# Inverse width transform of a spectral layer in one product of 40 weight columns instead of two of 32

## The chip, the cores and the metric

One NeuronCore of a Trainium2 chip runs the whole program, in fp32. The metric is the device time of one execution in microseconds (us). Three runs of the kernel before gave 2072.54, 2073.12 and 2073.96 us, median 2073.12 us. About 0.2% of that, 4.15 us, is what a measurement of this kernel can tell from no change.

## The reference, cut to what matters

64 images of 64x64 pixels go through a lift to 32 channels, four spectral layers, a small head, and then (not touched here) an attention-like scan and a gated feed-forward part.

```python
def _spectral_conv(x, w):                     # x: 64 images, 32 channels, 64 x 64
    x_ft = jnp.fft.rfft2(x, norm='ortho')
    out = jnp.einsum('bixy,ioxy->boxy', x_ft[:, :, :20, :20], w)
    out_ft = zeros(B, 32, H, W // 2 + 1).at[:, :, :20, :20].set(out)
    return jnp.fft.irfft2(out_ft, s=(H, W), norm='ortho')

for sw, cw, cb in four layers:
    x1 = _spectral_conv(x, sw)
    x2 = jnp.einsum('bchw,oc->bohw', x, cw) + cb
    x = gelu(x1 + x2)
```

The inverse transform is done as two products. For a pair of images, output channel and height mode, the width transform takes the 20 complex width modes Y to z = sum over kw of Y * exp(+i...), real and imaginary part, at 64 pixels of w. The height transform then takes z to real pixels.

## The kernel before, in words

Each of the four layers has a front, a back (not after the last) and a mixing of the modes with the layer's weights. The front is a loop of 32 iterations, each with two images (one pair). Every engine runs its own instruction stream with a hardware loop; semaphores order them, and nothing but the written order and the waits decides the schedule.

An iteration i of the front, in the order in which TensorE runs it (`pe_front`, L429):

1. `pe_inverse_w` (L371): waits until both halves of `yt` (the modes of the pair, width modes on the partitions) are there, then 128 products. Each takes 32 weight columns of `yt` and streams a table `g_w` of 64 columns through them; for each channel o, half of the height modes e, image b there are two, r = 0 for the real part and r = 1 for the imaginary part, with the same `yt` columns and different halves of the table. The results fill four PSUM banks, `SLOT[0]` and `SLOT[1]`, in two halves of 64 products.
2. `pe_conv` (L394): 16 products of the pointwise convolution over the pixels of the pair, from the one buffer `xt_in` (a part of z_buf). It waits for the load of that buffer (`load_conv`, L472, on SP's queue, 1 MB in layers 1 to 3 and 4 x 24 KB in layer 0), and the load of the next pair waits for the end of this step (`pe_cv`).
3. `pe_turn_modes` (L345) of pair i+1: 10 transposes of `t_in` into `SLOT[0]`.
4. `pe_inverse_h` (L409): 64 products that add the height transform to the convolution's sums in the banks of ps_p.

Around it: `inverse_w_out` (L387) copies the result of step 1 from PSUM to z_px, three of the four banks on DVE and the last on ACT. `modes_out` (L361) copies the transposed modes of pair i+1 to `yt`, image 0 on DVE and image 1 on ACT, two copies each. `cut_modes` (L335) on POOL cuts the modes of pair i+2 out of the array `modes` into `t_in`, one copy of 128x400. ACT also applies GELU to the four banks (L458) and issues the store of the pair's 1 MB result (L461).

In PSUM the real and imaginary part of a mode stand at partitions 64b + 32r, and `g_h2` has its rows at the same places.

Instruction counts in the trace are of TensorE's records: each fp32 matmul leaves two of PE and two of weight loads (PEld), each transpose one of each.

## Time and profile before

| | |
|---|---|
| median of three runs | 2073.12 us |
| the profiled execution | 2079.28 us |
| its span, first to last instruction | 2077.3 us |
| PE busy | 1749.5 us (84% of the span) |
| PEld busy | 1373.5 us (66%) |
| DVE busy | 995.9 us (48%) |
| ACT busy | 968.1 us (47%) |
| POOL busy | 322.8 us (16%) |
| DMA moved | 395.62 MB, mean 190 GB/s |
| mean granted TensorE clock | 0.946 of full speed |

The span lies 2.0 us under the profiled execution's time, and that time lies 6.2 us (0.3%) over the median of the three runs. The engines' shares are averages over very different stages: the four fronts take about 210 us each, the backs about 165 us each, and the last quarter is the tail, in which the change has no part.

### The profile page before, as it was taken

What the parts mean: (1) busy time and instruction counts of PE and PEld (TensorE: products, weight loads), DVE (VectorE), ACT (ScalarE), POOL (GpSimd) and SP (SyncE); (2) the same over time, 40 slices, a digit from 0 to 9 for tenths busy, and PEclk for the clock granted to TensorE, in tenths of its full rate; (3) what the DMA queues carried; (4) which work ended last, traced back from release to release, by engine and by line L of the source; (5) the groups of instructions that cost most, each with busy time, mean ns of one, the idle gap of its engine ahead of it and who ended that gap; (6) DMA issues with size and microseconds to landing.
All of it is one profiled execution on the core that took longest, in us unless ns stands there. A gap on an engine that the chain in (4) does not pass through costs nothing.

```text
span 2077.3 us, 180908 instructions
## 1 busy us (share of the span) xinstructions
PE 1749.5 (84%) x84186; PEld 1373.5 (66%) x84186; DVE 995.9 (48%) x1445; ACT 968.1 (47%) x1828; POOL 322.8 (16%) x265
## 2 busy tenths in 40 slices
PE   5899989998999799899997998999866665777685
PEld 5688878997777699877777998777633331222232
DVE  2444434554444355544443554444300007999748
ACT  1455544444555344445553444555577764222222
POOL 6011142001111500011115000111100001444100
PEclk8899998999999899999998999999999997999898
DMA  5444464674888756678886663888844430000000
GB/s 113 112 177 177 177 233 180 234 245 183 313 313 315 272 203 242 174 265 316 311 316 228 240 235 147 313 312 311 328 157 163 166 126 0 0 0 0 0 0 20
DMA packets 92560, 395.62 MB, mean 190 GB/s; under 512 B 29776, under 2 KB 46288, under 8 KB 46544
## 3 DMA queue, kind: packets, MB, share of 16 engines
q1 hardware_dynamic: 74064, 260.43, 36.8%
q10 hardware_dynamic: 18432, 134.23, 15.8%
q8 instruction: 54, 0.88, 0.2%
q14 instruction: 10, 0.08, 0.0%
HBM read 256.21 MB, written 138.41 MB: 190 GB/s over the span
## 4 chain that ended last, share of the span: by engine, by line
PE 57%; DMA 18%; DVE 12%; issue 7%; ACT 4%; POOL 0%; SPq 0%; DVEq 0%; ACTq 0%; POOLq 0%
PE ps_p L120 26%; PE ps_q L120 20%; DMA z_buf<-xt_scratch 16%; DVE z_buf L934 5%; PE ps_q L515 3%; PE ps_p L515 3%; DVE px_buf L931 2%; DMA px_buf<-xt_scratch 2%; PE ps_q L357 1%; ACT px_buf L690 1%; ACT g_b L690 1%; PE ps_p L846 1%; PE ps_p L808 1%; DVE h_t L698 1%; PE ps_q L149 1%
## 5 line engine op out<-in xcount | busy, mean ns | idle before, releaser
L391 DVE COPY z_buf<-ps_q 128x512 f32<-128x512 f32 x384 | 248.5, 688 | 348.9 <-PE ps_q L120 348.9
L120 PE MATMUL ps_q<-tabs,yt 40*32 40x64 f32 x32768 | 352.5, 228 | 28.3 <-issue 9.3
L120 PEld LDWEIGHTS ps_q<-tabs,yt 40*32 40x32 f32 x32768 | 334.4, 105 | 43.0 <-issue 42.9
L343 POOL COPY t_in<-modes 128x400 f32 (+1 forms) x132 | 119.0, 902 | 1231.1 <-PE ps_q L357 729.9
L458 ACT ACTIVATE px_buf<-ps_p 128x512 f32<-128x512 f32 x512 | 264.3, 603 | 94.8 <-PE ps_p L120 94.8
L120 PE MATMUL ps_p<-tabs,z_buf 64*64 64x64 f32 x16384 | 271.4, 221 | 0.0
L120 PEld LDWEIGHTS ps_p<-tabs,z_buf 64*64 64x64 f32 x16384 | 253.8, 136 | 8.8
L367 DVE COPY yt<-ps_q 40x320 f32<-40x320 f32 x264 | 127.6, 483 | 152.6 <-PE ps_q L357 150.8
L367 ACT COPY yt<-ps_q 40x320 f32<-40x320 f32 x264 | 111.3, 422 | 169.8 <-PE ps_q L357 168.3
L120 PE MATMUL ps_p<-z_buf,conv_w 32*32 32x512 f32 (+1 forms) x4096 | 151.0, 612 | 21.9 <-DMA z_buf<-xt_scratch 19.4
L391 ACT COPY z_buf<-ps_q 128x512 f32<-128x512 f32 x128 | 74.9, 585 | 175.7 <-PE ps_q L120 175.7
L120 PE MATMUL ps_p<-tabs,px_buf 64*64 64x40 f32 (+1 forms) x8448 | 143.4, 232 | 7.1 <-issue 7.1
L120 PEld LDWEIGHTS ps_p<-tabs,px_buf 64*64 64x64 f32 (+1 forms) x8448 | 137.8, 142 | 8.8 <-issue 8.4
L120 PE MATMUL ps_q<-tabs,h_w 64*64 64x40 f32 x7680 | 123.5, 227 | 11.0 <-issue 11.0
L357 PEld LDWEIGHTS ps_q<-tabs,t_in 64*128 64x128 f32 x1320 | 52.1, 140 | 119.0 <-issue 119.0
L120 PEld LDWEIGHTS ps_q<-tabs,h_w 64*64 64x64 f32 x7680 | 117.4, 135 | 14.6 <-issue 11.3
L120 PE MATMUL ps_p<-px_buf,fc 128*32 128x128 f32 (+1 forms) x1536 | 68.3, 390 | 48.6 <-ACT px_buf L690 28.2
L934 DVE TENSOR_TENSOR_SCAN z_buf<-px_buf 128x1024 f32<-128x1024 f32 x32 | 108.5, 3390 | 1.1
L698 DVE TENSOR_SCALAR h_t<-ps_p,h_bias 128x128 f32 (+1 forms) x32 | 11.2, 350 | 201.3 <-PE ps_p L120 201.3
L769 PE MATMUL ps_p<-modes,w_raw 128*128 128x512 f32 x128 | 68.2, 683 | 38.2 <-DVE px_buf L939 26.3
L1091 ACT ACTIVATE px_buf<-px_buf,w_raw 128x1008 f32<-128x1008 f32 x32 | 36.4, 1136 | 134.4 <-DVE px_buf L939 125.2
L120 PE MATMUL ps_q<-tabs,px_buf 64*64 64x40 f32 x4608 | 85.0, 236 | 16.6 <-issue 9.2
(208 smaller groups left out, 2270.0 us busy)
## 6 DMA issues: line engine op xcount, KB each, us to landing
px_buf<-xt_scratch SPq DMA_DIRECT2D x134, 1024.0 KB, 5.0
xt_scratch<-px_buf ACTq DMA_DIRECT2D x128, 1024.0 KB, 4.4
z_buf<-xt_scratch SPq DMA_DIRECT2D x96, 1024.0 KB, 5.1
w_raw<-in_sw SPq DMA_DIRECT2D x16, 400.0 KB, 10.4
px_buf<-in_x SPq DMA_DIRECT2D x4, 768.0 KB, 8.4
z_buf<-xr_scratch SPq DMA_DIRECT2D x128, 24.0 KB
xr_scratch<-z_buf SPq DMA_DIRECT2D x2, 768.0 KB, 8.3
xr_scratch<-g_b SPq DMA_DIRECT2D x2, 768.0 KB, 9.0
```

Of the source, the lines that this page charges most:

```text
L120: return pe.matmul(*a, skip_group_check=True, **k)
L343: nc.gpsimd.tensor_copy(dst, src).then_inc(s["t_in_ready"], 1)
L357: last = pe.transpose(SLOT[0][r][:, 64 * k:64 * k + 64], t_in[rows, 128 * k:128 * k + 128], ident[rows, rows])
L367: last = copy(dst[:, :, 0:KEPT].rearrange("p o (r x) -> p o r x", r=2), src[:, 16 * e:16 * e + 16, :, 0:KEPT // 2])
L391: return copy(z_px.rearrange("p (w o) -> p w o", o=CH)[:, :, c:c + 8], SLOT[half][e].rearrange("p (w o) -> p w o", o=8))
L458: nc.scalar.activation(xt_new[p][:, 512 * bank:512 * bank + 512], P_BANK[bank], ACT.Gelu).then_inc(s["x_ready"], 1)
L515: last = pe.transpose(dst, xt_b[p][rows, c:c + 128], ident[rows, rows])
L690: nc.scalar.activation(g_fc[p][:, c:c + 512], (Q_BANK, P_BANK)[dh][a], ACT.Gelu, bias=fc1_b[:, 0:1]).then_inc(s["f_act"], 1)
L769: last = pe.matmul(BANK[4 * h + 2 * m + k], bc_w[:, w:w + 128], u_c[:, 1024 * h + 512 * k:1024 * h + 512 * k + 512], start=True, stop=True)
L931: V.tensor_tensor(scan_in[:, r], du[:, r], src[:, :], ALU.mult).then_inc(s["bu_done"], 1)
L934: V.tensor_tensor_scan(scan_h[:, r], decay[:, r], scan_in[:, r], 0.0, ALU.mult, ALU.add).then_inc(s["scan_done"], 1)
L1091: A.activation(dst, src, ACT.Exp, scale=now[:, 0:1]).then_inc(s["decay_ready"], 1)
```

## The change

The real and the imaginary part come out of one product. A second copy of the modes, multiplied by i, is transposed as well, so that `yt` has for each channel 40 columns on 40 partitions: 20 height modes of Y, then 20 of iY. One product of 40 weight columns with the table's first 64 columns then gives the real part at 20 partitions and the imaginary part at the next 20.

```diff
@@ cut_modes, on POOL @@
-            dst = t_in[:, 0:640].rearrange("p (k b m) -> p k b m", b=2, m=64)[:, :, :, 0:40]
-            src = modes_s[:, :, :, image].rearrange("p k m b -> p k b m")
-            nc.gpsimd.tensor_copy(dst, src).then_inc(s["t_in_ready"], 1)
+            turned = t_in[:, :].rearrange("p (v k b r m) -> p v k b r m", v=2, k=KXI, b=2, r=2)[:, :, :, :, :, 0:KEPT]
+            src = modes_s[:, :, :, image].rearrange("p k (m r) b -> p k b r m", r=2)
+            for r in range(2):
+                nc.gpsimd.tensor_copy(turned[:, 0, :, :, r], src[:, :, :, r]).then_inc(s["t_in_ready"], 1)
+            nc.gpsimd.tensor_copy(turned[:, 1, :, :, 0], src[:, :, :, 1]).then_inc(s["t_in_ready"], 1)
+            pool.wait_ge(s["t_in_ready"], 4 * (TURNS * l + i) + 1)
+            pool.sem_inc(s["pool_waited"], 1)
+            nc.gpsimd.tensor_scalar(turned[:, 1, :, :, 1], turned[:, 0, :, :, 0], -1.0, None, ALU.mult).then_inc(
+                s["t_in_ready"], 1)
@@ pe_turn_modes @@
-            pe.wait_ge(s["t_in_ready"], TURNS * l + i + 1)
+            pe.wait_ge(s["t_in_ready"], 4 * (TURNS * l + i + 1))
...
-                pe.wait_ge(s["z_dve"], 2 * PAIRS * l + 2 * i - 1)
+                pe.wait_ge(s["z_dve"], 2 * PAIRS * l + 2 * i)
+                pe.wait_ge(s["z_act"], PAIRS * l + i)
             settle(pe)
-            for k in range(KXI):
-                for r in range(2):
-                    rows = slice(64 * r, 64 * r + 64)
-                    last = pe.transpose(SLOT[0][r][:, 64 * k:64 * k + 64], t_in[rows, 128 * k:128 * k + 128],
-                                        ident[rows, rows])
+            for v in range(2):
+                for k in range(KXI):
+                    for r in range(2):
+                        rows, c = slice(64 * r, 64 * r + 64), 640 * v + 128 * k
+                        last = pe.transpose(SLOT[v][r][:, 64 * k:64 * k + 64], t_in[rows, c:c + 128],
+                                            ident[rows, rows])
@@ modes_out, on DVE and ACT @@
-            for e in range(2):
-                src = ps_q[64 * b:64 * b + 40, 0:1024].rearrange("p (r x o) -> p o r x", r=2, o=CH)
-                dst = yt[64 * e:64 * e + 40, 512 * b:512 * b + 512].rearrange("p (o x) -> p o x", x=32)
-                last = copy(dst[:, :, 0:KEPT].rearrange("p o (r x) -> p o r x", r=2),
-                            src[:, 16 * e:16 * e + 16, :, 0:KEPT // 2])
+            for v in range(2):
+                src = ps_q[64 * b:64 * b + 64, 1024 * v:1024 * v + 1024].rearrange("p (r x o) -> p o r x", r=2, o=CH)
+                for e in range(2):
+                    dst = yt[64 * e:64 * e + 64, 640 * b:640 * b + 640].rearrange("p (o v x) -> p o v x", v=2, x=KEPT)
+                    last = copy(dst[:, :, v].rearrange("p o (r x) -> p o r x", r=2),
+                                src[:, 16 * e:16 * e + 16, :, 0:KEPT // 2])
@@ pe_inverse_w @@
-                            for r in range(2):
-                                to, c = 64 * b + 32 * r, 512 * b + 32 * (8 * half + o)
-                                last = mm(pe, SLOT[half][e][to:to + 32, o:o + 505:8],
-                                          yt[64 * e:64 * e + 40, c:c + 32],
-                                          g_w[(l + 1) % 2][64 * e:64 * e + 40, 64 * r:64 * r + 64], start=True, stop=True)
+                            c = 640 * b + 40 * (8 * half + o)
+                            last = mm(pe, SLOT[half][e][64 * b:64 * b + 40, o:o + 505:8], yt[64 * e:64 * e + 64, c:c + 40],
+                                      g_w[(l + 1) % 2][64 * e:64 * e + 64, 0:64], start=True, stop=True)
@@ pe_inverse_h @@
-                                      z_px[64 * b:64 * b + 64, 32 * w:32 * w + 64], g_h2[64 * b:64 * b + 64, :],
+                                      z_px[64 * b:64 * b + 40, 32 * w:32 * w + 64], g_h2[64 * b:64 * b + 40, :],
```

The tables `g_w` and `g_h2` get their rows at the new places; the counts that other steps compare `t_in_ready` with are multiplied by four. Nothing else differs.

TensorE's loop of the front. `ps_q<-tabs,yt` is `pe_inverse_w`, `ps_p<-z_buf,conv_w` `pe_conv`, `ps_q<-tabs,t_in` `pe_turn_modes`, `ps_p<-tabs,z_buf` `pe_inverse_h`; ISA and REGISTER_ALU rows are waits and counters. Before:

```order
L120 MATMUL ps_q<-tabs,yt 32x64 x128
L396 ISA
L400 REGISTER_ALU
L120 MATMUL ps_p<-z_buf,conv_w 32x512 x16
L347 REGISTER_ALU
L352 ISA
L357 MATMUL ps_q<-tabs,t_in 128x64 x10
L412 ISA
L120 MATMUL ps_p<-tabs,z_buf 64x64 x32
```

The same loop after the change:

```order
L120 MATMUL ps_q<-tabs,yt 40x64 x64
L403 ISA
L407 REGISTER_ALU
L120 MATMUL ps_p<-z_buf,conv_w 32x512 x16
L353 ISA
L358 REGISTER_ALU
L365 MATMUL ps_q<-tabs,t_in 128x64 x20
L419 ISA
L120 MATMUL ps_p<-tabs,z_buf 64x64 x32
```

The 128 products become 64 with wider weights, and the 10 transposes become 20; the order of the steps stays.

POOL's loop over the pairs, which cuts the modes out, before:

```order
L343 ISA
L343 COPY t_in<-modes 128x10x40
L1246 REGISTER_ALU
L1246 COMPARE_AND_BRANCH
L343 COPY t_in<-modes 128x10x40
```

and after the change:

```order
L344 ISA
L344 COPY t_in<-modes 128x10x20
L345 COPY t_in<-modes 128x10x20
L346 ISA
L348 TENSOR_SCALAR t_in<-t_in 128x10x20
L1253 REGISTER_ALU
L1253 COMPARE_AND_BRANCH
```

One copy of 400 elements per partition becomes three copies (two of L344, one of L345) and one multiplication of 200 each, the last behind a wait for the first.

## Rows read from the trace of the kernel before

**Rows 1.** Windows of layer 0's front and layer 1's front: busy time by engine, clock, DMA
```profile
core 0: us, PE busy (x) PEld busy (x) DVE busy (x) ACT busy (x) POOL busy (x), PEclk, DMA share, GB/s
97.00:290.00 193.00, 188.66 (x12670) 154.70 (x12662) 86.23 (x148) 103.83 (x208) 26.28 (x29) 1.00 0.45 175
498.00:694.00 196.00, 186.22 (x12539) 152.86 (x12524) 85.86 (x148) 102.23 (x206) 30.13 (x32) 1.00 0.85 315
```
**Rows 2.** Chain that ended last, by line: layer 0 150:164, then layer 1 595:625
```profile
by line: PE ps_q L120 46.0%; PE ps_p L120 45.6%; PE ps_q L357 6.5%; issue 2.1%
...
by line: DMA z_buf<-xt_scratch 51.4%; PE ps_p L120 31.8%; PE ps_q L120 10.3%; issue 3.1%; PE ps_q L357 3.0%; SPq L476 0.7%
```
**Rows 3.** Timeline of one iteration in layer 0
```profile
152.48 1.15 PE L120 MATMUL ps_p<-z_buf,conv_w 3*32 3x512 f32 x32
153.56 0.53 PE L357 MATMUL ps_q<-tabs,t_in 64*128 64x64 f32 x10
154.02 2.10 PE L120 MATMUL ps_p<-tabs,z_buf 64*64 64x64 f32 x128
154.13 0.98 DVE L367 COPY yt<-ps_q 40x320 f32<-40x320 f32 x2 [0.92 <-PE ps_q L357]
155.72 2.06 ACT L458 ACTIVATE px_buf<-ps_p 128x512 f32<-128x512 f32 x4 [0.73 <-PE ps_p L120]
156.25 2.72 PE L120 MATMUL ps_q<-tabs,yt 40*32 40x64 f32 x256
157.76 1.94 DVE L391 COPY z_buf<-ps_q 128x512 f32<-128x512 f32 x3 [2.65 <-PE ps_q L120]
159.00 1.15 PE L120 MATMUL ps_p<-z_buf,conv_w 3*32 3x512 f32 x32
```
**Rows 4.** Waits: TensorE's convolution on its load, layers 1 to 3
```profile
PE ps_p L120 <- DMA z_buf<-xt_scratch: 19.4, 60, 1.0
```
**Rows 5.** Chain in order of time, start and us: layer 1's loads, some iterations
```profile
501.18 5.28 DMA z_buf<-xt_scratch
508.05 5.39 DMA z_buf<-xt_scratch
...
524.03 2.72 PE ps_q L120 x159
528.22 5.13 DMA z_buf<-xt_scratch
534.93 5.16 DMA z_buf<-xt_scratch
```
**Rows 6.** Timeline: other bursts of TensorE, 32 transposes; 64 columns; and mixing
```profile
740.59 1.22 PE L515 MATMUL ps_q<-tabs,px_buf 64*128 64x64 f32 x32
743.34 2.54 PE L120 MATMUL ps_q<-tabs,h_w 64*64 64x40 f32 x160
461.83 0.28 PE L120 MATMUL ps_p<-modes,g_b 64*64 64x128 f32 x2
462.59 0.28 PE L120 MATMUL ps_p<-modes,g_b 64*64 64x128 f32 x2
```
**Rows 7.** Groups by line: ACT's copies of the modes, and POOL's copies
```profile
L367 ACT COPY yt<-ps_q 40x320 f32<-40x320 f32 x264 | 111.3, 422 | 169.8 <-PE ps_q L357 168.3
L343 POOL COPY t_in<-modes 128x400 f32 (+1 forms) x132 | 119.0, 902 | 1231.1 <-PE ps_q L357 729.9 <-DVE modes L323 501.1
L282 POOL COPY h_t<-w_raw 32x640 f32<-32x640 f32 x36 | 47.9, 1330 | 2.5 <-POOL t_in L343 0.5
```
**Rows 8.** Timeline: start of layer 1's front
```profile
476.86 0.85 POOL L343 COPY t_in<-modes 128x400 f32<-128x400 f32 x1 [151.71 <-DVE modes L323]
479.55 2.62 PE L120 MATMUL ps_q<-tabs,yt 40*32 40x64 f32 x189 [1.16 <-DVE yt L367]
483.53 1.27 PE L120 MATMUL ps_q<-tabs,yt 40*32 40x64 f32 x67 [1.36 <-issue]
484.74 2.01 PE L120 MATMUL ps_p<-z_buf,conv_w 32*32 32x512 f32 x32
```

More of the change, by code:

```diff
@@ L101, in build_kernel @@
         a_w = (h_w[:, 0:1280], h_w[:, 1280:2560])
-        yt = yt_buf[:, 0:1024]
+        yt = yt_buf[:, 0:1280]
         g_fc = (w_blk[:, 8192:12288], g_b[:, :])
@@ L274, in spread_weights @@
             pool.wait_ge(s["raw_in"], 64 * (l + 1))
-            pool.wait_ge(s["t_in_ready"], TURNS * l)
+            pool.wait_ge(s["t_in_ready"], 4 * TURNS * l)
             for j in range(4):
@@ L881, in tail_dve @@
             dve.wait_ge(s["c_act"], MIX_ACT * 4)
-            dve.wait_ge(s["t_in_ready"], 4 * TURNS)
+            dve.wait_ge(s["t_in_ready"], 16 * TURNS)
             u3 = u_pad.rearrange("p (b l) -> p b l", l=XROW)
@@ L1045, in tail_act @@
                 if c == 0:
-                    act.wait_ge(s["t_in_ready"], 4 * TURNS)
+                    act.wait_ge(s["t_in_ready"], 16 * TURNS)
                     act.wait_ge(s["tail_in"], 16)
@@ L1364, in dft_tables @@
             c = (248, 568)[par]
[L1365 to L1366 removed]
+            tab[re, c:c + 64], tab[im, c:c + 64] = (a * co)[w].T, (-a * si)[w].T
         tab[rows, 440 + 64 * b:504 + 64 * b] = 1.0
```

8 lines of the change are left out of this document (3 added, 5 removed).

## The prediction
> **What bounds the kernel now.** The page of the profile calls TensorE 84% busy, but that is a mean over stages, so I read the two kinds of front apart, first by windows, then by the chain of waits. In both fronts PE is busy at full clock nearly all the time; they differ in the DMA, 45% busy in layer 0 and 85% in layer 1 [rows 1]. The chain shows what that means [rows 2]. In layer 0 it never leaves TensorE. In layer 1 half of it is the load of the next pair's pixels, and the inverse width transform (ps_q L120) is 10% of it: there the loop is load, convolution, load, because the one buffer is reloaded only after the convolution has read it.
>
> Layer 0's iteration is one row after another of PE [rows 3]: convolution at 152.48, transposes at 153.56, height transform at 154.02, width transform at 156.25, convolution again at 159.00, so 6.52 us. In layers 1 to 3 the load takes over in most iterations: PE's convolution waited for it 60 times of 93, 19.4 us in all [rows 4]. A mean iteration there is thus 6.5 + 19.4/93 = 6.7 us. The load's own loop: two loads follow each other by 508.05 - 501.18 = 6.87 us with a load of 5.28, and by 6.71 us with one of 5.13 (528.22 to 534.93) [rows 5], so convolution, issue and waits add 1.59 us to a load. PE alone could do 6.5. Load and PE are nearly level now, and what PE saves in these three layers has almost nowhere to go.
>
> **What an iteration's steps cost after the change.** *Width transform.* Now 256 records in 2.72 us [rows 3]; one record alone lasts some 0.22, so the pace is (2.72 - 0.22)/255 = 9.8 ns. There will be 128 records, and their pace is shown by no row. Below: with 64 weight columns 160 records take 2.54 us, 14.6 ns each [rows 6], and the height transform's 128 take 2.10, 14.8 ns [rows 3], though one streams 40 columns and the other 64; so here the weight columns set the pace, and 40 of them would be 9.8 + 8/32 x 4.9 = 11.0 ns. The streaming sets another bound: the new products use four places in the array (two row halves, two column halves) as the mixing does, which has 28 records from 461.83 to 462.59, 27.1 ns each at 128 streamed columns [rows 6], so 13.6 ns at 64. I take 13.6, the larger: 0.22 + 127 x 13.6 ns = 1.95 us, 0.77 less. Ends: 1.62 us (11.0 ns) and 2.10 us (14.8 ns).
>
> First the row: 32 columns at 9.8 ns and 64 at 14.6 is a fixed part and a part by column. The Trainium skill (TensorE: Matmul & The Clock Gate, LDWEIGHTS) instead makes the weight load proportional to the columns alone, and gives columns/1.2 ns. By its proportion the step would be 2.72 x (128 x 40)/(256 x 32) = 1.70 us; by its absolute figure one load of 32 columns would take 27 ns, which 9.8 ns from record to record contradicts unless loads overlap. It is a rival below.
>
> *Transposes.* 32 of them take 1.22 us [rows 6], 32 ns each; 10 more cost 0.32 us of PE.
>
> *Copies of the modes to yt.* DVE's two take 0.98 us [rows 3], ACT's 0.422 each [rows 7]; the partitions grow from 40 to 64 but the elements per partition stay 320, so four take 1.96 and 1.69 us. They run beside the height transform. From the first transpose on: PE's way to the next width transform is 156.25 - 153.56 = 2.69, after it 3.01. DVE's way is 0.57 (first transpose to the copy's start) + 0.32 + 1.96 + 0.15 (end of a copy to PE, as at the layer's start) = 3.00. They are level; the cover is used up to the last, and costs nothing only by a hair.
>
> *The wait in front of the transposes.* They now write both slots and so need all four copies of z. From the width transform's start: its first half ends after 0.22 + 63 x 13.6 ns = 1.08, DVE starts 0.04 later, as now (1.51 after the start against 1.47 worked out), takes 1.94 [rows 3], and PE sees it 0.15 later: 3.21 us. PE's own way is 1.95 + 0.03 + 1.08 of convolution = 3.06. So a new wait of 0.15 us, for DVE. ACT has one such copy to DVE's three and is done before. Behind the waiting transposes PE has only the height transform queued.
>
> *GELU and store.* ACT's four copies end 0.11 us after the time at which the height transform's first half now releases GELU (155.72 - 154.13 = 1.59 against 1.70), so with the 0.32 of the transposes the store goes out 0.43 us later after a convolution than now. GELU (2.06 us) then ends 4.66 us after the first transpose, 0.3 before the next convolution needs its banks at 3.01 + 1.98 = 4.99.
>
> *POOL.* From 400 elements in 0.902 us and 640 in 1.330 [rows 7] 200 elements come to 0.55 us, four to 2.2 us and a wait, within an iteration that leaves POOL idle for over 5. The multiplication has no row of its own; POOL would have to need 6 us before it mattered in the loop, so I leave it at a copy's price. The height transform with 40 rows instead of 64 gets no gain: its rate is that of 64 columns.
>
> **The sum.** *Layer 0*: 3.21 + 3.01 = 6.22 us instead of 6.52, 31 times: -9.3 us. (The ends of the pace, by the half's end at 0.91 or 1.15 us: 6.05 us and -14.6, or 6.29 and -7.1.)
>
> *Layers 1 to 3*: PE now reaches its wait for the load with some 0.4 us to spare, and the load's loop alone counts: mean load plus 1.59. The loads in the chain are 5.1 to 5.4 us [rows 5], 6.7 to 6.9 us an iteration. What can be won is only the third of the iterations in which PE was a little later than the load. I take -0.02 us each, 93 times: -2 us, and as ends -7 and, if the later store disturbs the load, +9.
>
> *Starts of the four fronts*, where nothing hides anything [rows 8]: POOL 2.2 instead of 0.85, +1.35; transposes +0.32; copies +0.98. The first width transform takes 484.74 - 479.55 = 5.19 us there, in which PE pauses 1.36 with no wait, at "issue". With half the instructions it gains at least 0.77 and at most 2.6; I take 1.5. Net +1.15 each, +4.6 (ends +2 and +8). *Ends of the fronts*: the last store 0.43 us later, +1.7.
>
> -9.3 - 2 + 4.6 + 1.7 = -5.0 us. Against the profiled execution that is 2079.3 to 2074.3; against the median of the runs, which lies 6.2 lower, 2068.1 us, -0.24%. That is only just beyond the 0.2% (4.15 us) which a measurement can tell.
>
> **The rivals.**
> *A. The width transform keeps the pace of 64 columns* (14.8 ns), so the change does not do the half of what it says. For: both rows with four places in the array show it, at 40 as at 64 streamed columns. Against: those have 64 weight columns. Half done at 1.15, an iteration of 6.29: sum -2.8, 2070.3 us. Chance 0.15.
>
> *B. The weight columns alone set the pace*, 11.0 ns, and the streaming doesn't bind. The half is done after 0.22 + 63 x 11.0 ns = 0.91 us instead of 1.08, and DVE's three copies end by as much earlier: -14.6 in layer 0 instead of -9.3, sum -10.3, 2062.8 us. For: the mixing's pace may hold overheads of its own. Against: 27.1 ns there is what 128 columns need, and its weight loads of 64 columns could go at 14.6. Chance 0.12. By the proportion of the Trainium skill, named above, the half ends at 0.85 and layer 0 gives 7 us more than forecast, 2061 us; it falls in with this case.
>
> *C. Slower: the store meets the load.* Place: layers 1 to 3, where the DMA is 85% busy. The store goes out 0.43 us later against the load that follows, and reaches further into it. If load and store share the engines evenly, the load grows by up to half of 0.43, 0.2 us x 93 = +19, 2087 us; it decides from 0.05 us a load, when it has eaten the 5 us. Against: after an iteration bound by PE (6.5 us) the store already lies 0.3 nearer to the next load than after one of 6.8, and the loads behind are no longer: 5.13 after a piece of PE (528.22), 5.39 and 5.16 after a load (508.05, 534.93) [rows 5]. The Trainium skill (DMA: Bandwidth & Descriptors, Queues, rings and completion order) says that an engine takes turns between its queues by packet, by which overlapping work of the two would stretch both; those loads do not show it. Chance 0.15, at a typical 0.13 us a load, +12, 2080 us.
>
> *D. Faster still*: without PE's bound the load's loop in layers 1 to 3 falls to 6.63: -7 there, 2063 us. Chance 0.08.
>
> *E. Copies or GELU become the bound*: each has 0.0 to 0.3 us of cover; 0.1 us lost in each of 31 iterations of layer 0 costs 3 us, 2071 us. Chance 0.07.
>
> **How the numbers follow.** The forecast has 0.43. It lies within 1 us of the bound, so I give 0.28 of it to faster and 0.15 to no change. B and D are faster (0.20). Of A and E (0.22) 0.02 is faster, 0.19 no change and 0.01 slower. C is slower with 0.14 and no change with 0.01. That makes faster 0.50, same 0.35, slower 0.15. For the range: the low end lies a little under B and D, 2059; the high end takes most of C, 2081; C's full price stays out.
>
> **What the profile of the changed kernel should show.** 128 records of the width transform in 1.9 to 2.0 us; 20 transposes in 0.85; layer 0's convolutions 6.2 us apart, with a short wait of the transposes for DVE's z copy; DVE's four copies of the modes ending level with the height transform; layers 1 to 3 at 6.65 to 6.75 us with PE waiting for the load in nearly every iteration, by some 0.4 us; loads still 5.1 us; POOL busy 2.2 us an iteration; each front starting about a microsecond later. Wrong would be: a load over 5.2 us in the median (C), layer 0 at 6.3 or more (A, E), a granted clock in the fronts below the 1.00 that both have now [rows 1].

## The result and the profile after: 0.8% slower

| | before | after |
|---|---|---|
| median of 9 runs each, us | 2072.54 | 2088.28 |
| lowest and highest, us | 2064.23 to 2079.62 | 2077.46 to 2100.43 |
| profiled execution, its span, us | 2079.28, 2077.3 | 2089.72, 2087.9 |

The ratio is 1.008 with the interval [1.005, 1.011]. The change costs some 16 us where 5 were to be won, and the time lies above the range. The same comparison was repeated later on another chip (below) and gave 1.0088.

The page's first lines of the kernel after, busy time of the engines, and the shares of the chain of waits by engine:

```profile
PE 1709.9 (82%) x69122; PEld 1341.0 (64%) x69122; DVE 1117.8 (54%) x1709; ACT 1079.5 (52%) x2092; POOL 490.1 (23%) x661
...
PE 47%; DMA 27%; DVE 13%; issue 7%; ACT 4%; SPq 2%; POOL 0%; DVEq 0%; ACTq 0%; POOLq 0%
```

TensorE is busy for 39.6 us less than before, as meant, and more than that is lost to waits. Which ones, the waits of TensorE say:

```profile
PE ps_p L120 <- DMA z_buf<-xt_scratch: 66.0, 91, 1.4
PE ps_p L120 <- DMA z_buf<-xr_scratch: 16.3, 21, 1.4
```

The first row answers to [rows 4]: the convolution's wait for the 1 MB load of layers 1 to 3 has grown from 19.4 to 66.0 us. By itself that need not be a loss, since whatever TensorE saves there turns into this wait. The second row is nearly all new: in layer 0 TensorE waits 21 times for the four small loads of 24 KB, where before had one wait of 0.5 us.

Windows of layer 0's and layer 1's front, to be put beside [rows 1] (same columns):

```profile
97.00:290.00 193.00, 174.77 (x8464) 144.22 (x8463) 105.26 (x193) 119.08 (x248) 60.47 (x112) 0.93 0.43 163
500.00:705.00 205.00, 177.69 (x9194) 143.41 (x9186) 113.90 (x209) 129.51 (x269) 64.66 (x119) 1.00 0.83 305
```

In layer 0 the granted clock fell from 1.00 to 0.93, and the DMA engines move less than before, 163 instead of 175 GB/s: fewer iterations in the same time. The distances from one convolution to the next, read off the timeline over the four fronts, put a number on each:

| front of layer | 0 | 1 | 2 | 3 |
|---|---|---|---|---|
| mean iteration without the first, before, us | 6.52 | 6.69 | 6.72 | 6.74 |
| the same, after, us | 7.01 | 6.90 | 6.87 | 6.83 |
| first to last convolution, before, us | 204.9 | 209.2 | 210.3 | 210.5 |
| the same, after, us | 219.9 | 214.0 | 213.7 | 211.2 |

The fronts are 23.9 us longer together, 15.0 of it in layer 0. The rest of the span is 13.3 us shorter in this pair of profiles, which the change does not explain (see "What stays open" below).

Layer 0's iterations are not evenly longer. They take turns: 6.22, 7.41, 6.35, 7.02, 6.21, 7.44, 6.28, 7.09, 6.24, 7.30, then 8.71. The timeline of one such iteration, which answers to [rows 3] (start in us, length in us, engine, line, operation):

```profile
152.66 1.15 PE L120 MATMUL ps_p<-z_buf,conv_w 3*32 3x512 f32 x32 [0.76 <-DMA z_buf<-xr_scratch]
153.74 0.84 PE L365 MATMUL ps_q<-tabs,t_in 64*128 64x64 f32 x20
...
154.51 2.10 PE L120 MATMUL ps_p<-tabs,z_buf 40*64 40x64 f32 x128
154.63 1.72 ACT L376 COPY yt<-ps_q 64x320 f32<-64x320 f32 x4 [1.82 <-PE ps_q L365]
154.63 1.98 DVE L376 COPY yt<-ps_q 64x320 f32<-64x320 f32 x4 [1.67 <-PE ps_q L365]
...
156.75 2.00 PE L120 MATMUL ps_q<-tabs,yt 64*40 64x64 f32 x128
157.91 1.89 DVE L398 COPY z_buf<-ps_q 128x512 f32<-128x512 f32 x3 [1.31 <-PE ps_q L120]
158.60 0.34 ACTq L468 DMA_DIRECT2D xt_scratch<-px_buf  x1
...
159.32 1.15 PE L120 MATMUL ps_p<-z_buf,conv_w 3*32 3x512 f32 x32 [0.57 <-DMA z_buf<-xr_scratch]
```

The width transform takes 2.00 us where it took 2.72, and it is done at 158.75. The convolution could start there, and starts at 159.32, when the small loads have landed. An iteration of 8.7 us looks different (timeline, 20 us earlier):

```profile
130.42 1.15 PE L120 MATMUL ps_p<-z_buf,conv_w 3*32 3x512 f32 x32 [1.23 <-DMA z_buf<-xr_scratch]
...
132.28 3.51 PE L120 MATMUL ps_p<-tabs,z_buf 40*64 40x64 f32 x128
...
135.58 3.65 PE L120 MATMUL ps_q<-tabs,yt 64*40 64x64 f32 x128
```

After a wait of 1.23 us the same 128 products take 3.51 and 3.65 us instead of 2.10 and 2.00. The windows of this stretch and of the one behind it have the granted clock (behind the last engine's number):

```profile
131.50:138.50 7.00, 7.00 (x270) 6.93 (x264) 2.86 (x6) 3.75 (x8) 2.16 (x4) 0.57 0.27 97
139.00:145.00 6.00, 5.87 (x314) 4.70 (x308) 3.19 (x6) 4.34 (x9) 2.18 (x4) 0.97 0.35 124
```

0.57 is mostly the lower of TensorE's two levels, 1.2 instead of 2.4 GHz. Five iterations of layer 0 after the first have such a stretch, at full or part length, and their two transforms take 11.9 us more than at full clock. In before, whose TensorE hardly waits in layer 0, no iteration after the first does. The five begin with waits of 1.05 to 1.35 us, but other waits of 1.30 and 1.33 us in the same front were followed by none.

The chain of waits shows what holds that convolution (layer 0, 125.5:131.5), and the same in layer 1 (595:602):

```profile
by line: DMA z_buf<-xr_scratch 59.4%; SPq L486 23.0%; PE ps_p L120 18.1%; issue 6.3%
...
126.72 3.56 DMA z_buf<-xr_scratch
...
by line: DMA z_buf<-xt_scratch 80.7%; PE ps_p L120 16.0%; issue 2.9%; SPq L483 0.9%
...
595.10 5.65 DMA z_buf<-xt_scratch
```

So both fronts are now a loop of load and convolution, layer 0 mainly in every second iteration; in the others TensorE waits little (0.1 to 0.3 us in the most regular part of the front). The 1 MB load also takes longer from its issue to its landing, here by the source line of the load, median 5.3 us where before had 5.1 (minimum 4.8 in both):

```profile
DMA to landing us min/median/max: 4.8/5.3/9.2
```

**When a load is slow.** For each load I took from the trace's events how long before it the last store had been issued, and how long it took to land (loads of one kind sorted by that gap, means over a fifth of them; the gap of the small loads is that of the first of four, the landing that of the last):

| kernel, load | gap and landing, us |
|---|---|
| before, 1 MB | 2.50 → 5.10; 2.61 → 5.16; 2.68 → 5.15; 2.77 → 5.13; 3.00 → 5.07 |
| before, 4 x 24 KB | 2.51 → 4.79; 2.51 → 4.76; 2.51 → 4.72; 2.54 → 4.65; 2.65 → 4.76 |
| after, 1 MB | 2.07 → 5.42; 2.20 → 5.38; 2.32 → 5.27; 2.44 → 5.25; 2.67 → 5.09 |
| after, 4 x 24 KB | 1.74 → 5.77; 2.00 → 5.46; 2.48 → 4.77; 2.77 → 4.74; 3.12 → 4.69 |

From about 2.5 us on (the knee, below) the gap makes no difference. Below it a load lands later, the small loads by more than the gap is shorter. In both kernels the store of iteration i is issued a fixed time after the load of that iteration: 4.01 us before, 4.50 after, since GELU waits for more transposes and ACT has four copies instead of two. The gap at the next load is the iteration less that time. Before, an iteration bound by TensorE has 6.52 - 4.01 = 2.51 us: it sits on the knee. After, 6.22 - 4.50 = 1.72.

The DMA packets in the traces show where the knee comes from. The packets of a 1 MB store move from 0.85 us after its issue to 3.5 to 4.0 us after it. A load that meets no store has its first packet 0.9 us (small) or 1.0 us (1 MB) after its own issue. Behind a 1 MB store that packet comes no earlier than some 3.4 us after the store's issue, at any gap (the least in twelve traces is 3.36). In the changed kernel's layer 0, at a gap of 1.74, it comes 1.87 us after the load's issue, 3.62 after the store's: the load starts 1.0 us late and lands 1.0 us late. So load and store do not share the engines from the load's start on; its first packet waits until the store is all but through, and the wait is gone at a gap of 3.4 - 0.9 = 2.5 us.

From this the alternation follows. With a gap of 1.72 the small loads take about 5.8; load plus the 1.59 us of the prediction is 7.4, as the rows of 7.41 and 7.44 show. The next gap is then 7.4 - 4.5 = 2.9 us, the loads take 4.7, TensorE's 6.2 holds, and the gap is 1.7 again. For the 1 MB loads, whose landing moves less, the same settles at one value: 5.27 + 1.59 = 6.86 us, whose gap of 2.36 is that at which they take 5.27. The means after are 6.83 to 6.90.

### The profile page after: what moved, and what is told of

The parts are those of the page before. It is cut to its first block, busy times and chain, and to the rows that moved or that the text cites. A ratio compares the mean times of both kernels' runs of the same rounds, so it can differ in the third digit from the quotient of the medians.

```text
span 2087.9 us, 152084 instructions
## 1 busy us (share of the span) xinstructions
PE 1709.9 (82%) x69122; PEld 1341.0 (64%) x69122; DVE 1117.8 (54%) x1709; ACT 1079.5 (52%) x2092; POOL 490.1 (23%) x661
## 4 chain that ended last, share of the span: by engine, by line
PE 47%; DMA 27%; DVE 13%; issue 7%; ACT 4%; SPq 2%; POOL 0%; DVEq 0%; ACTq 0%; POOLq 0%
DMA z_buf<-xt_scratch 23%; PE ps_p L120 23%; PE ps_q L120 14%; DVE z_buf L941 5%; DMA z_buf<-xr_scratch 3%; PE ps_q L522 3%; PE ps_p L522 3%; DVE px_buf L938 2%; SPq L486 2%; ACT px_buf L697 1%; ACT g_b L697 1%; PE ps_p L853 1%; PE ps_q L365 1%; PE ps_p L815 1%; DVE h_t L705 1%
## 5 line engine op out<-in xcount | busy, mean ns | idle before, releaser
L344 POOL COPY t_in<-modes 128x200 f32 (+1 forms) x264 | 134.1, 534 | 1080.6 <-PE ps_q L365 596.6
L376 DVE COPY yt<-ps_q 64x320 f32<-64x320 f32 x528 | 255.2, 483 | 225.6 <-PE ps_q L365 220.1
L376 ACT COPY yt<-ps_q 64x320 f32<-64x320 f32 x528 | 222.6, 422 | 237.2 <-PE ps_q L365 232.6
L120 PE MATMUL ps_q<-tabs,yt 64*40 64x64 f32 x16384 | 272.0, 223 | 24.9 <-DVE yt L376 9.1
L120 PEld LDWEIGHTS ps_q<-tabs,yt 64*40 64x40 f32 x16384 | 255.2, 117 | 38.5 <-issue 38.0
L120 PE MATMUL ps_p<-tabs,z_buf 40*64 40x64 f32 x16384 | 277.4, 223 | 0.5 <-issue 0.5
L120 PEld LDWEIGHTS ps_p<-tabs,z_buf 40*64 40x64 f32 x16384 | 259.4, 138 | 9.5 <-issue 0.6
L365 PEld LDWEIGHTS ps_q<-tabs,t_in 64*128 64x128 f32 x2640 | 94.6, 141 | 123.5 <-issue 123.5
L365 PE MATMUL ps_q<-tabs,t_in 64*128 64x64 f32 x2640 | 112.4, 230 | 13.4 <-POOL t_in L348 12.7
L705 DVE TENSOR_SCALAR h_t<-ps_p,h_bias 128x128 f32 (+1 forms) x32 | 11.2, 351 | 199.4 <-PE ps_p L120 199.4
L1155 POOL TENSOR_TENSOR px_buf<-px_buf 128x1024 f32<-128x1024 f32 x32 | 76.4, 2387 | 123.7 <-DVE px_buf L946 123.7
```

The costliest lines, as they stand in the source:

```text
L120: return pe.matmul(*a, skip_group_check=True, **k)
L344: nc.gpsimd.tensor_copy(turned[:, 0, :, :, r], src[:, :, :, r]).then_inc(s["t_in_ready"], 1)
L365: last = pe.transpose(SLOT[v][r][:, 64 * k:64 * k + 64], t_in[rows, c:c + 128], ident[rows, rows])
L376: last = copy(dst[:, :, v].rearrange("p o (r x) -> p o r x", r=2), src[:, 16 * e:16 * e + 16, :, 0:KEPT // 2])
L1155: nc.gpsimd.tensor_tensor(y_t[:, r], y_t[:, r], hc[:, r], ALU.add).then_inc(s["y_added"], 1)
```

## The experiments

Three theories were told apart. **T1**: the store goes out later against the next load, which lands later. **T2**: POOL's (and the other engines') added copies disturb the load. **T3**: the two profiles came from chips with different loads, and the change itself does little. Kernels under one heading ran on one chip, each beside the kernel before.

### First chip: the store's time, POOL, half the change, the store in two pieces

The kernel before had 2056.38 us here (25 runs). No trace of it was kept, but in those of b_late and b_pool the 1 MB loads land in 4.8 us instead of 5.1, and all fronts are bound by TensorE.

**b_late**: before, with an unused copy on ACT ahead of the store.

```diff
+            nc.scalar.copy(yt_buf[:, 1408:1728], tabs[:, 0:320])
             act.wait_ge(s["x_ready"], X0 + 128 * l + 4 * i + 4)
             act.dma_start(xt_dram[:, i, :], xt_new[p]).then_inc(s[f"xt_store{p}"], 16)
```

> The kernel before with one ACT copy of 128x320 (0.42 us, of no use) ahead of each store of a pair's result; PE, POOL and DVE as before. Theory T1 (a load issued less than 2.5 us after the last store's issue lands later; the changed kernel's store is late): store issue moves from 4.01 to 4.43 us after the load's, the 16-way loads land in 5.25 to 5.4 us instead of 5.1, layers 1 to 3 run at 6.75 to 6.85 us an iteration, the small loads of layer 0 land in over 4.9 us, sum +8 to +16 us. Theory T2 (the extra copies on POOL, DVE and ACT slow the DMA's access to SBUF): loads stay at 5.1, time within 3 us of before.

Measured: 2055.25 us, 1.0003 [0.9981, 1.0025]. The copy did not delay what it was to delay: the DMA's issue waits only for GELU's semaphore, not for the copy, and the store still went out 4.01 us after the load. The iterations stayed at 6.53 to 6.56 us in all layers. It says nothing of T1; b_late2 does it rightly. It does say that one more copy on ACT in each iteration, by itself, costs nothing.

**b_pool**: before, with three more copies on POOL, for all of which TensorE waits.

```diff
+            spare = t_in[:, 640:1280].rearrange("p (k b m) -> p k b m", b=2, m=64)
...
             nc.gpsimd.tensor_copy(dst, src).then_inc(s["t_in_ready"], 1)
+            for n in range(3):
+                nc.gpsimd.tensor_copy(spare[:, :, :, 20 * n:20 * n + 20], src[:, :, :, 0:20]).then_inc(s["t_in_ready"], 1)
```

> The kernel before with three extra POOL copies of 200 elements a partition in every cut of the modes, TensorE waiting for all four. T1: store and load stay where they are, loads 5.1 us, iterations 6.52 and 6.7 us as before, and only the four starts of a front are later by 1.6 us each, +6 us. T2 with POOL as the culprit: loads of 5.25 us and more, iterations 0.15 longer, +15 to +20 us.

Measured: 2063.7 us, 1.0033 [1.001, 1.0055]. Loads 4.81 us, iterations 6.51 to 6.53: POOL's work in the loop costs nothing. The 7.3 us lie at the starts of the fronts, where TensorE waits for POOL: from POOL's first cut to the first convolution it takes 10.1, 9.6, 9.7 and 9.6 us in this trace, 7.3 us more in sum than in the first profile of before. T2 falls for POOL.

**a_half**: the change without its second product half: the transposes of iY and their copies out of PSUM are left out, so every product reads stale columns for that part.

```diff
@@ pe_turn_modes, and the same again in modes_out @@
-            for v in range(2):
+            for v in range(1):
```

> The changed kernel without the second copy's transposes and copies out of PSUM (what is left out: the part of yt that is multiplied by i, so the imaginary part; the 64 products of 40 columns and POOL's four operations stay). T1: store issue back at 4.0 us after the load's, loads back at 5.1 us, layers 1 to 3 at 6.65 to 6.7 us, layer 0 at 6.35 to 6.45 by the small load's own loop, not the 5.8 that TensorE would need; 2063 to 2070 us. T2: POOL still does its four operations, so loads above 5.2 us and layers 1 to 3 above 6.75.

Measured: 2057.44 us, 1.0008 [0.9989, 1.0026]. The store is back at 4.01 us after the load. Layers 1 to 3 fall to 6.44 to 6.47 us, which is load (4.87) plus 1.59; the 6.65 to 6.7 expected had been worked out with loads of 5.1. Layer 0 does not fall with them: 6.86, alternating, TensorE waiting 19.5 us in 25 waits for the small loads. So the expectation for layer 0 (6.35 to 6.45) was wrong, for a reason that T1 should have told me: a TensorE that is faster shortens the gap as much as a later store does. The trace has 5.37 us for the small loads at a gap of 2.14, 5.16 at 2.33, and 4.75 from 2.6 on. Six of its iterations have a stretch at the lower clock.

**a_split**: the change, each store in two pieces, the first issued after half of GELU, with 2 KB instead of 8 KB in one stretch.

```diff
-            act.wait_ge(s["x_ready"], X0 + 128 * l + 4 * i + 4)
-            act.dma_start(xt_dram[:, i, :], xt_new[p]).then_inc(s[f"xt_store{p}"], 16)
+                act.wait_ge(s["x_ready"], X0 + 128 * l + 4 * i + 2 * half + 2)
+                act.dma_start(xt_dram[:, i, :].rearrange("q (b h c) -> q h b c", b=2, h=2)[:, half],
+                              xt_new[p].rearrange("q (b h c) -> q h b c", b=2, h=2)[:, half]).then_inc(
+                                  s[f"xt_store{p}"], 16)
```

> The changed kernel with each store in two halves, the first after two of the four GELUs (1.0 us earlier), the second where the whole store was. T1: only half of the store is still ahead of the next load, so the loads land in 5.1 us again, layers 1 to 3 at 6.7, layer 0 at 6.3 to 6.4, 2062 to 2072 us. Rival: the load is delayed by the place of the last store issue, whatever its size: loads stay at 5.25 to 5.4 us and the time at 2085 or more.

Measured: 2154.45 us, 1.0472 [1.0431, 1.0512]; iterations of 7.68, 7.25, 7.29 and 7.28 us. An earlier first half did not help. Its trace shows another wait in place of the load's (one of TensorE, and one of ACT):

```profile
PE ps_p L120 <- ACT px_buf L465: 74.9, 102, 0.8
ACT px_buf L465 <- ACT px_buf L465: 94.9, 127, 0.8
```

The first store is issued by ACT between the two halves of GELU, waits there for the first half, and holds up the second by 0.75 us in each iteration; the convolution waits for the whole of GELU. For the 1 MB loads TensorE waits only 6 times, 4.8 us. So the edit broke the schedule on ACT and is no test of T1 by its time. Its small loads do bear on T1: at a gap of 1.56 to 1.59 us behind half a store they land in 5.0 to 5.1 us, where behind a whole one they took 5.8 at 1.74.

### Second chip: the change again, the late store, two pixel buffers

The kernel before had 2069.33 us here (14 runs).

**after_same_chip**: the changed kernel as it is.

> The changed kernel unaltered, beside the kernel before on the chip of this group. The chip of the last group landed the 1 MB loads in 4.8 us instead of 5.1, and the kernel before was PE-bound at 6.5 us in all four layers. T1 (a load issued less than 2.5 us after a store lands later, most of all the small loads of layer 0): if this chip is like that one, layer 0 again at 6.9 to 7.1 us with iterations of 6.2 and 7.3 in turn, layers 1 to 3 at 6.5 to 6.65, sum +5 to +15 us. T3 (the 0.8% were the chip, not the change): no difference from before.

Measured: 2087.36 us, 1.0088 [1.0061, 1.0115], 18 us where at most 15 was expected; iterations 6.97, 6.85, 6.79, 6.77; waits for the small loads 18.8 us. Chips do differ (2056 against 2069 us for the same kernel), but here both kernels ran on one, so T3 falls as the explanation of the loss.

**b_late2**: before, with a copy of 0.48 us on ACT for which the store's issue waits. TensorE's, DVE's and POOL's work is that of before.

```diff
+            nc.scalar.copy(yt_buf[:, 1408:1728], tabs[:, 0:320]).then_inc(s["late"], 1)
+            act.wait_ge(s["late"], PAIRS * l + i + 1)
             act.wait_ge(s["x_ready"], X0 + 128 * l + 4 * i + 4)
             act.dma_start(xt_dram[:, i, :], xt_new[p]).then_inc(s[f"xt_store{p}"], 16)
```

> The kernel before with an ACT copy of 128x320 (0.42 us, of no use) that the store's issue waits for, so that the store is really late (in the run b_late the issue did not wait for the copy and stayed at 4.01 us). T1: store issue at 4.45 to 4.5 us after the load's, so only some 2.05 us ahead of the next load's; the small loads of layer 0 land in 5.3 us or more instead of 4.7, layer 0 at 6.7 us or more an iteration though TensorE does what it did, +6 to +15 us. T2 (ACT, DVE and POOL traffic): no change.

Measured: 2091.78 us, 1.0141 [1.0088, 1.0194] (four runs, 2084.99 to 2109.64), more than the +6 to +15 expected. This is the run that shows T1: the old instructions, a store issued 4.43 instead of 4.01 us after the load, and the fronts take 6.95 us (layer 0, alternating) and 6.78 to 6.80. Its timeline in layer 0, of TensorE's convolutions and ACT's copy and store:

```profile
150.89 1.15 PE L120 MATMUL ps_p<-z_buf,conv_w 3*32 3x512 f32 x32 [0.56 <-DMA z_buf<-xr_scratch]
...
154.66 2.72 PE L120 MATMUL ps_q<-tabs,yt 40*32 40x64 f32 x256
156.04 0.48 ACT L460 COPY yt<-tabs 128x320 f32<-128x320 f32 x1
156.76 0.34 ACTq L463 DMA_DIRECT2D xt_scratch<-px_buf  x1
157.37 1.15 PE L120 MATMUL ps_p<-z_buf,conv_w 3*32 3x512 f32 x32
...
163.25 0.34 ACTq L463 DMA_DIRECT2D xt_scratch<-px_buf  x1
...
164.53 1.15 PE L120 MATMUL ps_p<-z_buf,conv_w 3*32 3x512 f32 x32 [0.67 <-DMA z_buf<-xr_scratch]
```

The convolution at 157.37 comes 6.48 us after the one before it and waits for nothing; the load behind it is issued on a gap of 6.5 - 4.43 = 2.07 us, lands in 5.5, and the next convolution comes 7.16 us later. Its waits: 11.6 us for the small loads (16 times), 26.2 us for the 1 MB ones. Its regular waits in layer 0 are 0.55 to 0.77 us long, and the granted clock stays at 0.99 (window 97:290).

**before_db** and **after_db**: both kernels with two pixel buffers, so that the load of pair i+1 waits for the convolution of pair i-1 and has a whole iteration more. The products' input z_px moves to h_w, TensorE's loop is unrolled by two, with a hint to fetch the loop's start ahead, and each buffer has its own semaphore.

```diff
-        xt_in = z_buf[:, 2048:4096]
+        xt_in = z_buf
-        z_px = z_buf[:, 0:2048]
+        z_px = h_w[:, 0:2048]
@@ load_conv @@
-            reached(sp, "pe_cv", PAIRS * l + i)
+            if first(i):
+                reached(sp, "pe_cv", PAIRS * l)
+            else:
+                reached(sp, "pe_cv", PAIRS * l + i - 1)
+            buf = xt_in[:, 2048 * par:2048 * par + 2048]
...
@@ pe_front @@
-            with pe.Fori(0, PAIRS) as i:
+            with nc.Fori(0, QUADS, engines=[mybir.EngineType.PE], hint_back_edge=True) as q:
+                for par in range(2):
+                    i = 2 * q + par
...
```

> The kernel before with two buffers for the convolution's pixels (all of z_buf; the inverse width transform's result goes to h_w), the load of pair i+1 issued when the convolution of pair i-1 is done, and TensorE's front loop unrolled by two. T1: no load wait is left in any layer, so every iteration is TensorE's 6.5 us; on a chip with 5.1 us loads -15 to -20 us, on one with 4.8 us loads 0 to -3 us. Rival: the loop of twice as many instructions pays an instruction fetch each time round, +0.2 us or more an iteration.

> The changed kernel with the same two buffers and unrolled loop. T1: the later store no longer delays a load that anybody waits for, and iterations are what TensorE and DVE's copies give, 6.2 us in all four layers: 0.3 x 124 = 35 us less than before_db, some 2020 us where before takes 2056. If the change's loss came from something else than the load (clock, POOL, copies), iterations stay at 6.5 or more.

Measured: before_db 2088.09 us, 1.009 [1.0059, 1.0121]; after_db 2053.24 us, 0.9925 [0.9895, 0.9954]. With the load out of the loop the changed kernel comes to what its instructions promise, 6.2 to 6.5 us an iteration from the fourth on, and no load is waited for. But before_db is faster than the 6.5 us expected as well: it has 6.24 and 6.6 to 6.7 us in turn. TensorE's rows in layer 0 of before_db:

```profile
203.40 1.15 PE L120 MATMUL ps_p<-z_buf,conv_w 3*32 3x512 f32 x32
...
209.67 1.14 PE L120 MATMUL ps_p<-z_buf,conv_w 3*32 3x512 f32 x32
...
213.59 2.73 PE L120 MATMUL ps_q<-tabs,yt 40*32 40x64 f32 x256 [0.25 <-issue]
216.31 1.15 PE L120 MATMUL ps_p<-z_buf,conv_w 3*32 3x512 f32 x32
```

The longer of the two has the way back to the loop's start in it. So of the two kernels with two buffers and the hint the changed one is faster by 0.07 to 0.18 us an iteration, and not by the 0.30 that the prediction had from 6.52. The first iteration of each front takes 12 to 17 us in before_db and 9 to 11 in after_db, with TensorE idle at "issue"; in the first profile of before it took 8.5 to 9.1. The unrolled loop thus has a price of its own, and before_db, expected to be 15 to 20 us faster than before, is 19 slower.

### Third chip: a small store, the unrolled loop, no hint

The kernel before had 2055.52 us here (13 runs).

**a_small0**: the change, with layer 0's stores from the third pair on cut to 128 of 2048 columns. The rest of layer 0's result is left out (the steps behind read the first pairs' rows).

```diff
-            act.dma_start(xt_dram[:, i, :], xt_new[p]).then_inc(s[f"xt_store{p}"], 16)
+            cols = 2048 if l or isinstance(i, int) else 128
+            to = PAIRS + p if l == 0 and isinstance(i, int) else i
+            act.dma_start(xt_dram[:, to, 0:cols], xt_new[p][:, 0:cols]).then_inc(s[f"xt_store{p}"], 16)
```

> The changed kernel with layer 0's stores, from the third pair on, cut to 128 of 2048 columns (left out: the rest of layer 0's result; the back of layer 0 and the front of layer 1 read the first pairs' rows instead, as many bytes as before). TensorE, DVE, ACT and POOL do what they do in the changed kernel. T1: with no big store in the way the small loads land in 4.7 us or less, layer 0 runs at 6.2 us an iteration with no iteration at half clock, where the changed kernel took 7.0; layers 1 to 3 stay at 6.75 to 6.9. If the clock or the copies made layer 0 slow, it stays near 7.0.

Measured: 2059.31 us, 1.0011 [0.9983, 1.0039]. Layer 0 falls to 6.44 us an iteration. Its small loads now land in 4.68 to 4.89 us at any gap from 1.64 to 2.41. Same engines, same late store, but a small one, whose packets are through 1.2 us after its issue: what a load waits behind is the store's bytes. The window of layer 0's front:

```profile
100.00:280.00 180.00, 170.16 (x8637) 138.18 (x8633) 106.97 (x196) 121.57 (x252) 60.97 (x112) 0.98 0.12 32
```

The clock is back at 0.98 as well, though not at 1.00: two iterations still have a short stretch at the lower level, one of them behind a wait of only 0.32 us. TensorE still waits 6.5 us in 18 waits, since load plus 1.59 is 6.3, a little over its own 6.2; the 6.2 us expected are not reached. Layers 1 to 3, with their full stores, have 6.64 to 6.70. The unaltered change was not run on this chip; after_unrolled was, with full stores, and its small loads land in 5.9 us at a gap of 1.79. The added copies on DVE, the part of T2 that no run tries by itself, are all in a_small0, whose small loads are quick, and not in b_late2, whose loads are late.

**after_unrolled**: the change with the unrolled loop and the hint, but one pixel buffer.

> The changed kernel with TensorE's front loop unrolled by two as in after_db, but one buffer: the control of after_db. T1: layers as in the changed kernel (layer 0 at 7.0, the others at 6.75 to 6.9), and the starts some 5 to 10 us each later by instruction fetch, so slower than the changed kernel by 10 to 40 us. If the unrolled loop were what made after_db fast, it is fast here too.

Measured: 2106.37 us, 1.0218 [1.0175, 1.0261]; iterations 7.14, 6.76, 6.71, 6.82, first ones of 7.7 to 11 us. That is 51 us over the kernel before, where the change alone cost 16 and 18 on two other chips: unrolling alone gains nothing and costs some 34 us. The gain of after_db comes with the second buffer (and the move of z_px that makes room for it, which was not tried by itself).

**after_db_nohint**: after_db without the hint.

> after_db without the prefetch hint for the loop's back edge. T1 says nothing of it; if the hint costs more at the starts than it saves in the loop, this is up to 10 us faster than after_db, otherwise iterations grow by a fetch each time round, 0.5 us or more per two pairs.

Measured: 2032.42 us, 0.9884 [0.9844, 0.9923]; from the fourth iteration on 6.20 to 6.23 us in layer 0 and 6.2 to 6.4 in the others. This beats both kernels.

### Fourth chip: both kernels with two buffers and no hint

The kernel before had 2068.26 us here (7 runs).

**before_db_nohint**: before_db without the hint, to price the change alone under two buffers.

> The kernel before with two pixel buffers and TensorE's loop unrolled by two, without the hint. T1: no load wait; iterations of 6.5 us in all layers; first iterations of each front as late as in after_db_nohint (about 5 us each); 2055 to 2075 us beside a before of 2055 to 2072.

Measured: 3188.24 us, 1.5394 [1.533, 1.5459], with a mean granted clock of 0.756; iterations of 16.3, 17.7, 11.2 and 18.1 us in the four layers. TensorE's largest wait, and the page's queue that carries instructions:

```profile
PE ps_q L120 <- issue: 702.9, 271, 7.3
...
q8 instruction: 518, 8.49, 1.1%
```

The second row's numbers are packets and MB; before has 54 and 0.88, after_db_nohint2 61 and 1.00. Over the 64 rounds of the loop that is (8.49 - 0.88)/64 = 0.12 MB more a round. So TensorE fetches code again in nearly every round of this loop and idles for it. The loop of two iterations has 1704 records of TensorE where the changed kernel's has 1232 (2 x (128 + 32 + 20 + 128) x 2 with the weight loads), and that one stays. The comparison I wanted fails on this. It shows something else: with half the products in the width transform, an unrolled loop without the hint keeps its code.

**after_db_nohint2**: after_db_nohint once more, on this chip.

> after_db_nohint once more, on the same chip as before_db_nohint. T1: 6.2 to 6.35 us an iteration, so 20 to 37 us less than before_db_nohint and at least 1% under before. If the two are level, the change gives nothing even where no load is waited for, and its cost is not the load's.

Measured: 2034.36 us, 0.9848 [0.9826, 0.987], 1.5% below the kernel before. Timeline in layer 1 and the window of its front:

```profile
520.25 1.15 PE L120 MATMUL ps_p<-z_buf,conv_w 32*32 32x512 f32 x32
...
521.52 0.84 PE L365 MATMUL ps_q<-tabs,t_in 64*128 64x64 f32 x20
...
524.54 2.00 PE L120 MATMUL ps_q<-tabs,yt 64*40 64x64 f32 x128
...
526.48 1.15 PE L120 MATMUL ps_p<-z_buf,conv_w 32*32 32x512 f32 x32
527.88 0.84 PE L365 MATMUL ps_q<-tabs,t_in 64*128 64x64 f32 x20 [0.25 <-ACT h_w L398]
...
500.00:665.00 165.00, 156.29 (x8123) 126.39 (x8127) 100.50 (x184) 113.78 (x237) 56.48 (x104) 1.00 0.90 334
```

6.23 us from convolution to convolution with no wait for a load, the store issued as late as in the change (ACTq at 526.36, just ahead of the convolution), and 334 GB/s instead of 305. The lateness has not gone away: at a gap of 1.55 us the small loads take 6.0 us and the 1 MB ones 5.6 to 5.8. Nothing waits for them any more.

## Why the prediction was wrong, point by point

**TensorE, DVE, ACT and POOL: right.** The width transform was to take 1.95 us and takes 2.00 (14.0 ns a record; rival A's 14.8 would give 2.10, rival B's 11.0 gives 1.62). At 14.0 it lies between the forecast's 13.6 and rival A's pace, so it does not tell which of the two bounds holds. The estimate by the weight proportion of the Trainium skill (TensorE: Matmul & The Clock Gate, LDWEIGHTS), 1.70 us, is not borne out. 20 transposes 0.84 us (forecast 0.85), DVE's four copies 1.98 (1.96), ACT's 1.72 (1.69), height transform unchanged at 2.10. POOL needs 1.00 + 0.54 + 0.70 = 2.24 us (2.2), though its multiplication takes 0.70 where I gave it a copy's 0.55. The store goes out 0.49 us later after a convolution (0.43). Where the loads let it, layer 0's iteration is 6.2 us, as forecast: every other one in the change (6.21 to 6.35), and with two buffers and no hint all from the third on (6.20 to 6.23).

**The new wait of the transposes: about right, on another engine.** Forecast were 0.15 us for DVE's copy of z. With two buffers TensorE waits 0.25 us for ACT's copy in the row at 527.88; in the changed kernel it is mostly hidden behind the wait for the load.

**The step that failed: "Layer 0: 3.21 + 3.01 = 6.22 us instead of 6.52, 31 times: -9.3 us".** It took the chain's word that layer 0 never leaves TensorE [rows 2] and asked only whether the copies were late next. The small load was late next: before, its 4.7 us plus 1.59 make 6.3 us, 0.2 under TensorE's 6.5, so even an undisturbed load would have left of the 0.30 us only 0.2. And it was disturbed. The term came out at +15.0 instead of -9.3. Of these 24.3 us the new wait for the small loads has 15.8 (16.3 - 0.5), and the stretches at the lower clock 11.9; the two overlap, since a slow iteration has no wait behind it, so these are not shares of a sum. Every sign that the prediction named for being wrong came: the median load over 5.2 us, layer 0 over 6.3, and a granted clock below 1.00 in a front. It gave the clock no price. A DMA share of 45% [rows 1] does not say that a load in that front is quick.

**"Layers 1 to 3: -2 us" and its end of +9.** The term came out at 4.8 + 3.4 + 0.7 = +8.9 us, at that end, but partly by luck: the first iterations of these three fronts became 1.4, 1.4 and 2.1 us shorter, which no term had, and without them the loops cost +13.7 us. It is rival C's mechanism in rival C's place, the later store that meets the load. That rival I argued down with three loads that were "no longer" after an iteration of TensorE [rows 5]. They could not be: their gap of 2.5 us was the smallest that this kernel has, and the knee lies there. A row that shows no effect up to the edge of what a kernel does says nothing of the other side, and the change went there by 0.8 us (0.5 of a later store, 0.3 of a shorter iteration). Its picture of load and store sharing the engines evenly was wrong too: the load starts later, by 0.5 us for the 1 MB loads at a gap of 2.07. My typical price for the rival, 0.13 us a load, is what the medians of the events show, 5.12 and 5.25 us; that layer 0 is hit too, and harder, stood in none of the cases. So it is luck that the rival's full price, 2087 us, lies by the measured 2088.28. The rule of the Trainium skill that stood beside it (DMA: Bandwidth & Descriptors, Queues, rings and completion order: an engine takes turns between its queues by packet) agrees in direction with the runs, b_late2 above all. But the load's first packet comes only 3.4 us or more after the store's issue, so the two do not alternate piece by piece. The profile has 144 packets for a store, 9 for each of the 16 engines; the rule fits if these 9 count as one turn, which no run here shows.

**Starts of the fronts, +4.6: about right.** From POOL's first cut to the first convolution it took 7.92, 7.87, 7.78 and 8.12 us before, and takes 9.16, 8.89, 8.83 and 8.91 after, 4.1 in sum. In layer 1 the first width transform now has no pause at "issue", but runs at half pace (granted clock 0.50 in the window 493.3:497):

```profile
488.02 0.97 POOL L344 COPY t_in<-modes 128x200 f32<-128x200 f32 x2 [151.08 <-DVE modes L323]
489.43 0.70 POOL L348 TENSOR_SCALAR t_in<-t_in 128x200 f32<-128x200 f32 x1
493.33 3.65 PE L120 MATMUL ps_q<-tabs,yt 64*40 64x64 f32 x128 [2.16 <-DVE yt L376]
496.92 1.57 PE L120 MATMUL ps_p<-z_buf,conv_w 32*32 32x512 f32 x32
```

**What stays open.** Outside the stretches from first to last convolution the profile after is 13.3 us shorter than before, although each start is a microsecond longer. The same rest is 1242 us in the profile of before, 1237 in b_late, 1240 in b_pool, 1230 in after_same_chip, 1229 in a_small0, and 1228 in b_late2, which has the starts of before. So it varies by over 10 us with no edit to those parts. Of the 13.3 us, 5.2 lie ahead of the first convolution, where no pair's result has been stored yet, 5.5 behind the last front and 2.6 between the fronts; the later store can have no share in the first part, and whether it has one in the others I can't say. The forecast's +1.7 us for the last stores cannot be told apart from this. Open is also which of several waits of one length is followed by a stretch at the lower clock, and what the change is worth under two buffers without the hint. With the hint, before_db and after_db give 6.42 to 6.46 against 6.25 to 6.35 us an iteration from the fourth on, and every second iteration of before_db takes 6.24, as long as the best kernel's; before_db_nohint could not be compared. So the 1.5% of that kernel are not shown to be the change's more than the second buffer's.

## What to carry to other kernels

Before shortening an engine's loop, work out for every transfer in it how long it may take, also in the stage whose chain names only the engine; here a load with 0.2 us of slack took over as soon as the engine gained 0.3. Look at when stores are issued against the next load, not only at whether something waits for them, and note which distances the old kernel never had. Where a load and a convolution form a loop through one buffer, give it the second buffer first: the same change cost 0.8% with one buffer and was part of a kernel 1.5% faster with two.

## What the runs showed of the hardware

- **A load behind a store.** Small loads (4 x 24 KB) land in 4.7 us when their first is issued 2.5 us or more after a 1 MB store, in 5.5 at 2.0 to 2.1, in 5.8 at 1.7 and in 6.0 at 1.55; 1 MB loads in 5.1 and 5.4 (at 2.07). Behind a store of one sixteenth of the size the small ones take 4.7 to 4.9 at any gap.
- **Where the delay comes from.** The first packet of a load came no earlier than 3.4 us after the issue of the 1 MB store ahead of it on another queue, whose packets moved until 3.5 to 4.0 us; with no store in the way it came 0.9 to 1.0 us after the load's own issue.
- **A feedback through that delay.** Where the delay grows faster than the gap shrinks (1.0 us for 0.8) the iterations take turns, 6.2 and 7.4 us; where it grows more slowly they settle on one value.
- **Short waits and the clock.** With waits of up to 1.4 us, the longer ones in every second iteration, came stretches at 1.2 GHz in five of 31 iterations, and a granted clock of 0.93 in a front that had 1.00. With regular waits of 0.55 to 0.77 us (b_late2) it was 0.99. The length of one wait did not decide: 1.33 us was followed by no such stretch, 0.32 us (a_small0) by one.
- **Code of a loop.** TensorE's loop of 1232 records kept its code; that of 1704, without the hint, fetched 8.5 MB over the run, and its iterations took 11 to 18 us instead of 6.3. With the hint to fetch the loop's start ahead it did not (before_db, 1.11 MB, 2088 us). Where the code stayed anyway, the kernel with the hint did less well (a ratio to before of 0.9925 with it, 0.9884 and 0.9848 without, each on another chip; the first two intervals overlap).
- **Products of 40 weight columns.** With four places of the array in use and 64 streamed columns, they go at 14.0 ns a record in the changed kernel, against 9.8 ns for 32 weight columns and 14.8 for 64.
